# Scaling and bending on ScalarE in the node stage and the first relational stage of a graph network

**Profile.** The page is one execution under the profiler, slowest core; times in us unless marked ns, Lnnn a source line. Parts: engine busy times, 40 slices in busy tenths (PEclk is TensorE's granted clock), DMA queues, the critical chain, the costliest instruction groups (busy, mean ns, idle before and its releaser), DMA issues. The chain is left out here.

```text
span 5962.5 us, 83046 instructions
## 1 busy us (share of the span) xinstructions
PE 3576.0 (60%) x20253; PEld 2893.9 (49%) x20253; DVE 4538.0 (76%) x9881; ACT 2129.5 (36%) x5553; POOL 3189.2 (53%) x3170
## 2 busy tenths in 40 slices
PE   6505554543222199996454888885999964444442
PEld 3202222322222199996111777674899963444442
DVE  9868886886788677787775788885676758888886
ACT  0003333443222144442565344443333324444443
POOL 7514446775777555551001444442565537777776
PEclk9856665555555589897565799897777876666655
DMA  2116653333666554441343556653999954443442
GB/s 55 41 38 188 188 175 90 100 103 89 86 98 98 80 96 93 88 93 39 113 139 116 96 111 110 111 111 66 187 208 205 207 154 112 111 108 108 108 108 66
DMA packets 519843, 669.14 MB, mean 112 GB/s; under 512 B 236610, under 2 KB 255521, under 8 KB 519758
## 3 DMA queue, kind: packets, MB, share of 16 engines
q1 hardware_dynamic: 414070, 567.45, 29.0%
q0 software_dynamic: 100992, 99.78, 20.7%
q10 hardware_dynamic: 4696, 1.07, 0.1%
HBM read 375.19 MB, written 296.99 MB: 113 GB/s over the span
## 5 line engine op out<-in xcount | busy, mean ns | idle before, releaser
L810 POOL DMA_INDIRECT ra_g<-x,last_i x392 | 376.2, 960 | 418.8 <-DVEq L2421 308.5
L810 POOL DMA_INDIRECT rb_g<-sum2a,last_i x392 | 399.7, 1020 | 280.4 <-DVEq L2421 153.0
L810 POOL DMA_INDIRECT a_g<-h,last_i x392 | 386.4, 986 | 287.2 <-DVEq L1816 176.7
L1857 PE MATMUL rb_m_ps<-wrel,rb_by_rel 128*128 128x64 f32 x3136 | 456.4, 320 | 42.6 <-DVEq L2441 42.6
L1857 PEld LDWEIGHTS rb_m_ps<-wrel,rb_by_rel 128*128 128x128 f32 x3136 | 452.1, 235 | 47.3 <-DVEq L2441 47.3
L821 POOL DMA_INDIRECT out<-a_y,out_i x392 | 402.2, 1026 | 135.9 <-issue 118.5
L810 POOL DMA_INDIRECT ca_g<-x_info,src_i x392 | 388.5, 991 | 159.7 <-issue 119.3
L810 POOL DMA_INDIRECT cb_g<-sum0a,last_i x392 | 401.4, 1024 | 131.8 <-issue 128.8
L810 POOL DMA_INDIRECT a_g<-sum2b,last_i x392 | 395.5, 1009 | 119.5 <-issue 119.5
L1857 PE MATMUL a_m_ps<-wrel,a_by_rel 128*128 128x64 f32 x3136 | 398.9, 293 | 0.0
L1857 PEld LDWEIGHTS a_m_ps<-wrel,a_by_rel 128*128 128x128 f32 x3136 | 393.4, 209 | 0.0
(11 more groups left out here) (625 smaller groups left out, 10511.2 us busy)
## 6 DMA issues: line engine op xcount, KB each, us to landing
x_info<-nf_x SPq DMA_DIRECT2D x48, 528.0 KB, 2.7
z_nodes<-nf_z SPq DMA_DIRECT2D x49, 512.0 KB, 3.1
rb_nz<-z_nodes SPq DMA_DIRECT2D x49, 512.0 KB, 10.4
nf_x<-in_x SPq DMA_DIRECT2D x48, 512.0 KB, 4.6
rb_nx<-in_x SPq DMA_DIRECT2D x48, 512.0 KB, 6.7
out<-rb_ny SPq DMA_DIRECT2D x48, 512.0 KB, 5.3
state<-a_s SPq DMA_DIRECT2D x49, 264.0 KB, 3.7
sum0a<-ca_s SPq DMA_DIRECT2D x49, 256.0 KB, 2.5
```

The costliest lines, as they stand in the source:

```text
L810: return pool.indirect_dma_start(out=tile, out_offset=None, in_=dram_t, in_offset=bass.IndirectOffsetOnAxis(ap=idx, axis=0))
L1857: last = nc.tensor.matmul(m_ps[:, t * D:(t + 1) * D], by_rel[:, rr, t * P:(t + 1) * P], wrel[:, which, rr, :], start=(rr == 0), stop=(rr = ...
```

**Starting point.**

| what | value |
|---|---|
| time, median of 3 runs | 5966.05 us (5953.16 to 6002.41) |
| the profiled execution: its time, its span | 5964.16 us, 5962.5 us |
| busy share of the span: PE, DVE, ACT, POOL | 60%, 76%, 36%, 53% |
| node stage: scaled rows nf_h written by DVE, first and last of 49 | 431.2 to 903.1 us |
| relational stage: scaled rows ra_hs written by DVE, first and last of 49 | 3270.0 to 4076.9 us |
| busy in 480 to 880 us: PE, DVE, ACT | 204.44, 323.94, 133.56 of 400 us |
| busy in 3320 to 4050 us: PE, DVE, ACT | 644.92, 609.36, 330.47 of 730 us |
| nf_h on DVE (L1196, 128x1024), one | 1224 ns |
| nf_sq on ACT (L1045), nf_ht on ACT (L1143), one | 1056 ns, 1003 ns |
| statistics of z on DVE (L1202), two of them in the timeline | 1.28 us |
| ra_hs and ra_hd on DVE (L2451, 128x512 each), one | 692 ns, 683 ns |
| ra_sq on ACT (L1045, 128x1024), copy of ra_hs on ACT (L2274, 128x512), one | 1058 ns, 630 ns |
| start of the copy ra_hst on ACT (L2294) in the chunk of rows 2 | 3711.17 us |
| start of ra_wcur on DVE (L2431), and of the parting by type behind it (L1851), there | 3718.74 us, 3718.92 us |
| granted TensorE clock in a node chunk: product, transposes | 0.50, 1.00 |

**Task.**

```python
# x: 100000 nodes x 64 features, 50000 edges (src, dst) sorted by dst, 8 edge types
h = jnp.maximum(_layernorm(x, axis=-1), 0.0)          # centre, scale by 1/sqrt(var + eps), bend at zero
x = x + gcn(h)                                        # two convolutions over the edges
h = jnp.maximum(_layernorm(x, axis=-1), 0.0)
x = x + edge_attention(h)
h = jnp.maximum(_layernorm(x, axis=-1), 0.0)
x = x + rgcn(h)                                       # two relational layers, batch norm between them:
    # mean per (dst, type) of h[src], times w1[type], plus h @ root1 + b1
h = jnp.maximum(_layernorm(x, axis=-1), 0.0)
x = x + attention(h)
```

**Patch.** In the node stage ScalarE scales and bends the second eight of the 16 rows of each partition, one instruction with a scale per partition for each; VectorE keeps the first eight. TensorE waits for both. The statistics of z move from VectorE's finish(n) to its middle, one chunk later, so that they stand between the centring and the variance. In the first relational stage ScalarE writes the source rows twice (a broadcast) and the target rows once, in 16 instructions, and VectorE only makes the reciprocal.

```diff
                     squares(act, x2[c.k][:, :, :], sq[c.k][:, :, :], centred, squared, c)
                     deviation(act, var[c.k][:, :], sd[c.k][:, :], summed, rooted, c)
+                def bend(c):
+                    ready(act, scaled, c)
+                    free(act, h_turned, c)
+                    for t in range(T, TN):
+                        last = nc.scalar.activation(h[c.k][:, t, :], x2[c.k][:, t, :], ACT.Relu,
+                                                    scale=scale[c.k][:, t:t + 1])
+                    last.then_inc(h_bent[c.k], 1)
...
-                leading(act, CH, norm, product)
+                def norm_and_bend(c):
+                    norm(c)
+                    bend(c)
+                leading(act, CH, norm_and_bend, product)
...
                     ready(pe, h_ready, c)
+                    ready(pe, h_bent, c)
...
+                    free(dve, h_bent, c)                       # node stage, front
...
                 def middle(c):
-                    pass
+                    if not (isinstance(c.index, int) and c.index == 0):
+                        seen(prev(c))
...
                     st.link(dve.tensor_tensor(scale[c.k][:, :], scale[c.k][:, :], mean[c.k][:, :], ALU.mult))
+                    dve.sem_inc(scaled[c.k], 1)
                     free(dve, h_turned, c)
-                    dve.scalar_tensor_tensor(h[c.k][:, :, :], x2[c.k][:, :, :], 0.0, bc(scale[c.k][:, :], TN),
+                    dve.scalar_tensor_tensor(h[c.k][:, 0:T, :], x2[c.k][:, 0:T, :], 0.0, bc(scale[c.k][:, 0:T], T),
                                              ALU.max, ALU.mult).then_inc(h_ready[c.k], 1)
-                def finish(c):
+                def seen(c):
                     ready(dve, z_ready, c)
...
-                skewed(dve, st, CH, front, middle, back, finish)
+                skewed(dve, st, CH, front, middle, back, lambda c: None)
+                seen(at(CH // 2, 0))
...
                     if first:                                  # relational stage, ScalarE
                         ready(act, h_ready, c)
-                        nc.scalar.activation(hs[c.k][:, :, 1, :], hs[c.k][:, :, 0, :],
-                                             ACT.Copy).then_inc(h_twice[c.k], 1)
+                        free(act, h_turned, c)
+                        for t in range(T):
+                            nc.scalar.activation(hs[c.k][:, t, :, :], xc[c.k][:, t, None, :].broadcast_to([P, 2, D]),
+                                                 ACT.Relu, scale=mean[c.k][:, t:t + 1])
+                        for t in range(T):
+                            last = nc.scalar.activation(hd[c.k][:, t, :], xc[c.k][:, T + t, :], ACT.Relu,
+                                                        scale=mean[c.k][:, T + t:T + t + 1])
+                        last.then_inc(h_twice[c.k], 1)
...
                     if first:                                  # relational stage, VectorE, front
+                        free(dve, h_twice, c)
                         centre_apart(dve, st, x[c.k][:, :, :], xc[c.k][:, :, :], mean[c.k][:, :], 2 * T, centred, c)
...
                         ready(dve, rooted, c)
-                        st.link(dve.reciprocal(mean[c.k][:, :], sd[c.k][:, :]))
-                        free(dve, h_turned, c)
-                        for to, a in ((hs[c.k][:, :, 0, :], 0), (hd[c.k][:, :, :], T)):
-                            st.mark(dve.scalar_tensor_tensor(to, xc[c.k][:, a:a + T, :], 0.0,
-                                                             bc(mean[c.k][:, a:a + T], T), ALU.max, ALU.mult))
-                        st.wait()
-                        dve.sem_inc(h_ready[c.k], 1)
+                        dve.reciprocal(mean[c.k][:, :], sd[c.k][:, :]).then_inc(h_ready[c.k], 1)
```

More of the change, by code:

```diff
@@ L1081, in nodes_first @@
                 (gathered, got_out, x_in, x_out, merged, centred, squared, summed, rooted, h_ready,
-                 h_turned, ht_ready, z_made, z_ready, z_seen, z_out) = [sems("nf_" + n, ctx) for n in (
+                 h_turned, ht_ready, z_made, z_ready, z_seen, z_out, scaled, h_bent) = [sems("nf_" + n, ctx) for n in (
                      "gathered", "got_out", "x_in", "x_out", "merged", "centred", "squared", "summed",
-                     "rooted", "h_ready", "h_turned", "ht_ready", "z_made", "z_ready", "z_seen", "z_out")]
+                     "rooted", "h_ready", "h_turned", "ht_ready", "z_made", "z_ready", "z_seen", "z_out",
+                     "scaled", "h_bent")]
                 block = ctx.enter_context(nc.Block())
```

**Predicted.** The prediction took ScalarE's program order to bound the node stage through a ring, and VectorE's wait for the weighting of m to cost the relational stage: 5966 + 51 + 11 = 6028 us, range 5985 to 6062 us.

**After the run.** The kernel now needs 2.6% more time.

The changed kernel takes 6131.06 us (median of 4 runs, 6129.6 to 6136.58) against 5969.83 us for the kernel before (4 runs): 161 us more, a ratio of 1.0265 with a 95% interval of 1.0221 to 1.0309. The profiled execution has a span of 6134.8 us.

A forecast was written before the change was run, and what follows sets the result against it.

The forecast's parts named there:

- ring: Node stage, one z copy to the next: 10.9 us a chunk against 9.83, adding about 1.05 us per chunk, 51 us.
- VectorE's relief: Work taken off VectorE: 0.6 us of bending per node chunk, 1.4 us of scalings per relational chunk.
- The way to the other side: Full-clock product, node ring 9.0 us (-39 us); relational scalings overlap better (-23 us): about 5904 us; chance over 1% faster 0.08.
- The price of the small scalings: ScalarE: eight node scalings 1.70 us; relational sixteen about 3.9 us, eight broadcast at 0.28 and eight at 0.21 each.
- the weighting of m alone: Relational stage: weighting ends 2.05 us later, VectorE had 1.89 us in hand; about 0.2 us per chunk added, 11 us.

**Why the prediction was wrong.**

The forecast was 6028 us, with 5985 to 6062 us as its range, and 6131 us were measured: the direction was right, the size was not. The node stage was to lose most (51 of 62 us); in fact the relational stage lost more (91.3 of 161.9 us).

- **Direction and main reason, the node stage.** The prediction said that the bend of chunk n+1, put ahead of the copy of chunk n, joins a ring (statistics, variance, bend, copy, product, copy of z) that then sets the chunk, and that this costs more than VectorE's relief gives. That holds: the node stage went from 9.83 to 11.30 us a chunk, and with the bend moved behind that copy, the same instructions otherwise, it took 8.68 us. The way to the other side that the prediction named, a product at the full clock, did not come: in two chunks of the changed kernel the product ran at a granted clock of 0.50, as before.
- **The size of the node ring.** Forecast 10.9 us, measured 11.30 on average. In one turn of 11.56 us in the changed kernel's timeline the bend holds ScalarE for 1.93 us and not 1.70, the copy of z starts 3.96 us after the product does, which was counted at 3.69 us, and the statistics start 0.27 us after the end of the z copy, where 0.15 us were counted for all hand-offs together. 51 us were forecast for the stage and 70.6 measured.
- **The price of the small scalings.** Those of 64 elements were priced from the eight weighted copies ra_roots, which read PSUM and take 312 ns each, eight in 1.70 us; the broadcast ones of 128 elements were put at an estimated 0.28 us apiece. The new ones read SBUF: 332 ns each at 64 elements, eight in 2.02 us, and 386 ns at 128, eight in 2.45 us. The sixteen of the relational stage take 4.26 us and not 3.9. The Trainium skill, "ScalarE: Activation LUTs", section "What ACT_TABLE_LOAD costs", gives 186 ns + 0.833 ns per element, about 93 ns for each operand read by pointer, and an overlap of about 93 ns between neighbours: an estimate from that page of 332 and 386 ns. The traces agree (medians of 332 and 386 ns), and their pitch, (2.02 - 0.332) / 7 = 0.241 us, agrees with the overlap too. The copies from PSUM of the kernel before do not lie on that figure: medians of 312 ns for ra_roots and 344 ns for ra_m, both 64 elements wide.
- **The failed step: TensorE's counts and transposes in the relational stage, a term put at nothing.** The prediction looked for the loss in the weighting of m alone, 0.2 us a chunk, 11 us in all. The stage lost 91.3 us. ScalarE's longer bend also holds back the square of the sums, on which TensorE's step counts wait, and behind the counts stand the transposes that VectorE needs. Both kernels have slow counts: 28 of the 45 chunks before in which they can be read, 43 of 44 in the changed kernel, as TensorE idles 3.23 us ahead of them on average where it idled 1.98. The granted clock was 0.50 in the slow counts of one chunk before and of two in the changed kernel. Before, VectorE was hardly held up by it; its wait for the transposes was 6.3 us over the stage, and in the changed kernel it is 62.2 us. With TensorE kept busy by matmuls on zeros in that idle stretch, every count ran at the full clock (1.88 us), the wait was 9.1 us and the stage took 59.0 us less. The one chunk from which the prediction read its terms was a quick one, with counts of 1.88 us after 1.40 us of idle time; the next one had 3.58 us after 3.19. The Trainium skill, "TensorE: Matmul & The Clock Gate", section "Part 1: The HAM clock gate", calls the throttled rate the default, which activity releases; the trace agrees, with 1.00 in the products and 0.50 in the counts behind the longer idle stretch.
- **The rest of that stage.** 91.3 - 59.0 = 32.3 us, where 11 were forecast. This sets the kernel before, whose clock was not kept up in the counts, beside a changed kernel whose clock was. How much the kernel before would gain by it was not run; VectorE waits only 6.3 us for the transposes there. The mechanism of the rest was the forecast one: with the clock kept up VectorE still waited 124.3 us for the weighting of m, against 16.8 us in the kernel before. Per chunk the rest is 0.67 us instead of 0.2; by the prediction's own sum 0.36 us of that difference is the 4.26 us of bending against 3.9.
- **VectorE's relief.** It came (its busy time fell by 81 us over the kernel), but its two waits in the relational stage, for the weighting and for the transposes, grew from 23.1 to 193.4 us. With the target rows back on VectorE, 0.7 us more work for it in each chunk, they were 37.9 us and the stage was 101.4 us shorter than in the changed kernel.

**The main cause, outright:** ScalarE executes in program order and the change puts 1.9 us of bending (node stage) and 4.3 us (relational stage) ahead of copies and weightings that other engines wait for. That turned 9.83 us a chunk into 11.30 in the node stage, where moving the bend alone brought 8.68, and 16.81 into 18.71 in the relational stage, where 1.23 us a chunk (59.0 us / 48) go away when TensorE is kept at its full clock, and the whole loss of the stage goes away when the target rows, 2 us of that bending, are back on VectorE. With only the node stage changed the kernel lost 1.09%, with only the relational stage changed 1.68%. What was not tried is the bend of the relational stage in another place of ScalarE's order, the kernel before with TensorE kept busy, and the moved bend of the node stage with the relational stage as before.

**What to carry to other kernels.**

Work that is moved to a lightly loaded engine costs nothing only if it stands behind, not ahead of, whatever others wait for on that engine: draw the ring through the engine's program order, and put the moved work into its longest idle stretch (here the 3.9 us in which ScalarE waited for the product). Slack is used up before time is lost, so the loss need not grow with the work moved: with 2.45 us of bending on ScalarE the relational chunk was 16.60 us, with 4.26 us it was 18.71. When a wait ahead of TensorE grows, price what follows it at half the clock as well, and look at who waits for it. Read several chunks in a row before taking one as typical: in the relational stage of the kernel before quick and slow chunks were mixed, and one quick chunk had 2.35 us between the end of its transposes and the start of VectorE's parting by type, which reads them, the slow one behind it 0.04 us.

**What the runs showed of the hardware.**

- Counts of the same shape took 1.88 us at the full clock and 2.6 to 3.6 us otherwise. In the kernel before, they were quick behind idle stretches of 0.54 to 1.60 us and slow behind stretches of 1.45 to 3.21 us: 1.88 us behind 1.60 us of idle time in one chunk, 3.00 us behind 1.57 us in another. The length of the idle stretch alone did not decide it.
- Matmuls whose operands are all zero kept the granted clock at 1.00: 2.74 us of them per chunk made the whole kernel faster, a ratio of 1.0154 against 1.0265.
- A scaling on ScalarE with its source in SBUF took 332 ns for 64 elements, weighted copies of the same width from PSUM medians of 312 and 344 ns; eight in a row took 2.02 us from SBUF, 1.70 and 1.73 us from PSUM.
